# Spreading the own tokens' decays over the partitions by bfloat16 products instead of two DRAM broadcasts

## The diff under test

The decays of the own tokens no longer go to DRAM. Their logarithms are written four times side by side, so that one transpose puts them on 4 x 32 partitions; ScalarE takes the exponential, and VectorE splits the float32 numbers into three bfloat16 pieces that add up to them exactly, on three of the four groups of partitions. For each head one product of a 0/1 column, repeated 128 times, with the pieces puts the head's row on all 128 partitions in PSUM (32 products, four to a bank, `spread_decays`), from where the scan reads it. The identity rows that the scan adds move from a PSUM bank to SBUF. The carried decays still go over DRAM, on their own semaphore, behind the same weight loads as before but without a broadcast ahead of them. The warm-up products become 13 ahead of the transposes and read a constant that is there when the engines start, so that the fill by VectorE and the wait for it go. The table of banks is laid out anew, with eight more fills. The remaining calls of `spread_decays` (3 to 7), not shown, stand between `carried(0)` and `carried(3)`.

```diff
-WARM = (10, 2)
+WARM = (13, 2)
...
-        warm = sb("warm", [P, 512], BF16)
 
         v, e, u, c_, lnu, dt = (sb(n, [P, 2, HEADS]) for n in ("v", "e", "u", "c_", "lnu", "dt"))
-        neg, d_a = c_, lnu
-
-        decay_t = warm[0:HEADS, :].bitcast(F32).rearrange("h (s t) -> h s t", s=2)
+        neg, pre_a = c_, lnu[:, PRE, :]
+        own_a = sb("own_a", [P, 4, HEADS])
+
+        carried_t = sb("carried_t", [HEADS, P])
+        own_t = sb("own_t", [P, P])
+        own_rest = sb("own_rest", [P, P])
+        pieces = sb("pieces", [P, P], BF16)
+        spread = sb("spread", [P, HEADS], BF16)
+        eye = sb("eye", [P, 4, P])
...
-            def load_decays(n):
-
-                sp.wait_ge(decays_out, 2 * 16)
-                heads = slice(n * HEADS // 2, (n + 1) * HEADS // 2)
-                sp.dma_start(m[:, n * GROUPS // 2:(n + 1) * GROUPS // 2, :, :].rearrange("p d h t -> p (d h t)"),
-                             decay_rows[0, heads, :].rearrange("h t -> (h t)").partition_broadcast(P)).then_inc(decays_in[n], 16)
-
             def load_carried():
-                sp.wait_ge(decays_out, 2 * 16)
+                sp.wait_ge(carried_out, 16)
                 for a in range(2):
                     heads = slice(a * HEADS // 2, (a + 1) * HEADS // 2)
                     sp.dma_start(cp[HD * a:HD * a + HD, :, :].rearrange("p j t -> p (j t)"),
-                                 decay_rows[1, heads, :].rearrange("h t -> (h t)").partition_broadcast(HD)).then_inc(carried_in, 16)
+                                 decay_rows[heads, :].rearrange("h t -> (h t)").partition_broadcast(HD)).then_inc(carried_in, 16)
...
-            load_decays(0)
             load_wz(1)
             load_carried()
-            load_decays(1)
...
-                dve.wait_ge(decays_in[d * 2 // GROUPS], 16)
-                await_full(dve, "eye")
+                reached(dve, "eye_ready")
+                pb = await_full(dve, ("dec", d))
                 place = m[:, d, :, :].rearrange("p h t -> p (h t)")
-                made(dve.tensor_tensor_scan(place, place, bank[FILLS["eye"][0]][:, :], 0.0, ALU.mult, ALU.add), "scanned")
+                ins = dve.tensor_tensor_scan(place, pb[:, :], eye[:].rearrange("p h t -> p (h t)"), 0.0, ALU.mult, ALU.add)
+                is_free(ins, ("dec", d))
...
-                made(dve.memset(warm[:], 1.0), "warm_ready")
...
-                made(dve.scalar_tensor_tensor(d_a[:], dt[:], -1.0, exp_a.unsqueeze(1).to_broadcast([P, 2, HEADS]), ALU.mult, ALU.mult),
-                     "da_ready")
+                for part, place, copies in ((OWN, own_a[:], 4), (PRE, pre_a.unsqueeze(1), 1)):
+                    made(dve.scalar_tensor_tensor(place, dt[:, part, :].unsqueeze(1).to_broadcast([P, copies, HEADS]), -1.0,
+                                                  exp_a.unsqueeze(1).to_broadcast([P, copies, HEADS]), ALU.mult, ALU.mult), "da_ready")
...
+            def first_pieces():
+
+                reached(dve, "own_t_ready")
+                reached(dve, "first_zeroed")
+                made(dve.tensor_copy(pieces[:], own_t[:]), "piece_step")
+
+            def rest_of_first():
+                reached(dve, "piece_step", 1)
+                made(dve.tensor_tensor(own_rest[64:P, :], own_t[64:P, :], pieces[64:P, :], ALU.subtract), "piece_step")
+
+            def second_pieces():
+                reached(dve, "piece_step", 2)
+                made(dve.tensor_copy(pieces[64:P, :], own_rest[64:P, :]), "piece_step")
+
+            def rest_of_second():
+                reached(dve, "piece_step", 3)
+                made(dve.tensor_tensor(own_rest[96:P, :], own_rest[96:P, :], pieces[96:P, :], ALU.subtract), "piece_step")
+
+            def third_pieces():
+                reached(dve, "piece_step", 4)
+                made(dve.tensor_copy(pieces[96:P, :], own_rest[96:P, :]), "pieces_ready")
...
+            first_pieces()
             expert_hidden(1)
+            rest_of_first()
             prefix_weight()
+            second_pieces()
             tap(3, 1)
+            rest_of_second()
             tap(3, 2)
+            third_pieces()
             tap("bc", 3)
             tap(4, 1)
             tap(4, 2)
...
             def decays():
                 pb = await_full(act, "cum")
-                reached(act, "first_zeroed")
-                made(act.activation(decay_t.rearrange("h s t -> h (s t)")[:, 1:2 * P], pb[0:HEADS, P + 1:3 * P], ACT.Exp), "decay_t_ready")
-                reached(act, "decay_t_ready")
-                act.dma_start(decay_rows[0], decay_t[:, 0, :]).then_inc(decays_out, 16)
-
-                act.dma_start(decay_rows[1].rearrange("(a j) t -> j a t", a=2), decay_t[:, 1, :]).then_inc(decays_out, 16)
+                made(act.activation(carried_t[:], pb[0:HEADS, 2 * P:3 * P], ACT.Exp), "carried_t_ready")
+                made(act.activation(own_t[:, 1:P], pb[:, P + 1:2 * P], ACT.Exp), "own_t_ready")
+                reached(act, "carried_t_ready")
+
+                act.dma_start(decay_rows.rearrange("(a j) t -> j a t", a=2), carried_t[:]).then_inc(carried_out, 16)
                 is_free(act.activation(carry[:], pb[:, 0:HEADS], ACT.Exp), "cum")
...
-                pb = await_free(act, "eye")
                 act.wait_ge(loaded_a, 16)
-                is_full(act.activation(pb[:, :].rearrange("p (h t) -> p h t", h=4), ident.unsqueeze(1).to_broadcast([P, 4, P]), ACT.Copy), "eye")
+                made(act.activation(eye[:], ident.unsqueeze(1).to_broadcast([P, 4, P]), ACT.Copy), "eye_ready")
...
-                reached(pool, "scanned", d + 1)
+                await_read(pool, ("dec", d))
...
+            def place_spread():
+                pool.wait_ge(loaded_c, 16)
+                made(pool.tensor_copy(spread[:], small["spread"]), "spread_ready")
...
-                reached(pe, "da_ready")
-                pe.matmul(pb[:, 0:HEADS], small["tri_after"], d_a[:, PRE, :], start=True, stop=True)
-                pe.transpose(pb[0:HEADS, P:2 * P], d_a[:, OWN, :], ident)
-                ins = pe.matmul(pb[0:HEADS, 2 * P:3 * P], d_a[:, OWN, :], small["tri_upto"], start=True, stop=True)
+                reached(pe, "da_ready", 2)
+                pe.matmul(pb[:, 0:HEADS], small["tri_after"], pre_a, start=True, stop=True)
+                pe.transpose(pb[:, P:2 * P], own_a[:].rearrange("p c h -> p (c h)"), ident)
+                ins = pe.matmul(pb[0:HEADS, 2 * P:3 * P], own_a[:, 0, :], small["tri_upto"], start=True, stop=True)
                 is_full(ins, "cum")
+
+            def spread_decays(d):
+
+                pb = await_free(pe, ("dec", d))
+                reached(pe, "spread_ready")
+                reached(pe, "pieces_ready")
+                for n in range(4):
+                    head = 4 * d + n
+                    ins = pe.matmul(pb[:, n * P:n * P + P], spread[:, head:head + 1].to_broadcast([P, P]), pieces[:], start=True, stop=True)
+                is_full(ins, ("dec", d))
...
             def open_clock_gate(n):
+                some = nc.const_aps.tensor(1.0, [P, 512], BF16)
                 for _ in range(n):
-                    pe.matmul(bank[7][:, :], warm[:, 0:P], warm[:], start=True, stop=True)
-
-            reached(pe, "warm_ready")
+                    pe.matmul(bank[7][:, :], some[:, 0:P], some, start=True, stop=True)
+
             open_clock_gate(WARM[0])
...
             transpose_x(0)
+            spread_decays(0)
             expert_block(0)
             gate_z(0)
+            spread_decays(1)
             match_bc()
             transpose_x(1)
             project_x(7)
+            spread_decays(2)
             expert_block(3)
...
+        "spread": np.tile(np.eye(HEADS, dtype=f32), (4, 1)) * (np.arange(P) // HEADS != 1).astype(f32)[:, None],
```

More of the change, by code:

```diff
@@ L45 @@
           ("wgate", KH * NE))
-PACK_C = (("tri_after", P), ("tri_upto", P), ("has_prefix", 1), ("iota", NE), ("d_col", CT), ("mnorm", CT), ("ln2", KH))
+PACK_C = (("tri_after", P), ("tri_upto", P), ("has_prefix", 1), ("iota", NE), ("d_col", CT), ("mnorm", CT), ("ln2", KH),
+          ("spread", HEADS))
 X_ORDER = (0, 1, "bc", 2, 3, 4, 5, 6, 7)
@@ L60 @@
 FILL_ORDER = (
[L61 to L66, removed]
[3 rows of a table removed]
-     (("mdown", 1), 4), (("mht", 2), 7), (("mht", 3), 1)])
+    [(("x", 1), 0), (("xr", 0), 1), (("xr", 1), 2), ("xn", 3), ("dt", 4), ("gate", 5), (("x", "bc"), 6),
+     (("x", 0), 7), (("x", 2), 1), (("x", 4), 2), (("x", 3), 3), ("cum", 4), (("g", 1), 5), (("up", 1), 7),
+     (("x", 6), 4), (("z", 1), 0), (("x", 5), 1), (("xt", 0, PRE), 5), (("xt", 0, OWN), 7), (("dec", 0), 3),
+     (("g", 0), 6), (("up", 0), 2), (("z", 0), 0), ("sb", 5), (("dec", 1), 7), (("xt", 1, PRE), 1),
+     (("xt", 1, OWN), 6), (("x", 7), 3), (("g", 3), 5), (("dec", 2), 0), (("up", 3), 7), (("cy", 0), 1),
+     (("z", 2), 6), (("dec", 3), 5), (("cy", 1), 4), (("ht", 0), 2), (("xt", 2, PRE), 0), (("dec", 4), 1),
```

(25 more changed lines are left out.)

## The program it belongs to

```python
xn = layernorm(x)
s = attn(xn)                 # mamba2 block and a dense MLP, below
g = silu(experts(xn))        # top 2 of 8 experts, and a shared one
out = x + s * g

# inside attn, for 32 heads of 64 rows, 64 states, L = 256 tokens:
dt = softplus(xn @ dt_proj.T + dt_bias)
A = -exp(A_log)
def step(h, inp):
    x_t, dt_t, B_t, C_t = inp
    dA = exp(A[None, :] * dt_t)
    h = dA[..., None, None] * h + dt_t[..., None, None] * x_t[..., None] * B_t[:, None, None, :]
    y = einsum('bhps,bs->bhp', h, C_t) + D[None, :, None] * x_t
    return h, y
y = rmsnorm(scan(step) * silu(z)) @ out_proj.T
h = x + y
attn = h + (silu(gate(h)) * up(h)) @ mlp_out.T
```

## Where the time went without the edit

| | before |
|---|---|
| time, slowest core, median of 3 runs | 93.81 us (92.52 to 93.89) |
| span of the profiled execution, slowest core (core 7) | 91.9 us |
| spans of cores 0 to 7 | 89.3, 86.1, 85.5, 91.1, 90.5, 85.1, 85.7, 91.9 us |
| TensorE busy, of the span | 85.8 us (93%) |
| VectorE / ScalarE / GpSimd busy | 54.3 / 49.8 / 34.7 us |
| DMA moved | 19.00 MB, mean 207 GB/s |
| broadcasts m<-decay_rows | 2 of 1024 KB, 13.7 us from issue to landing |
| broadcasts cp<-decay_rows | 2 of 512 KB, 16.2 us from issue to landing |
| warm-up products before the first transposes | 10, from 1.46 us; first transposes at 6.69 us on core 7, at 5.77 us on core 5 |

### Profiler output for the unedited kernel

The page is one execution under the profiler, slowest core; times in us unless marked ns, Lnnn a source line. Parts: engine busy times, 40 slices in busy tenths (PEclk is TensorE's granted clock), DMA queues, the critical chain, the costliest instruction groups (busy, mean ns, idle before and its releaser), DMA issues.

```text
span 91.9 us, 1496 instructions; the slowest of 8 cores (85.1 to 91.9 us)
## 1 busy us (share of the span) xinstructions
PE 85.8 (93%) x489; PEld 69.3 (75%) x489; DVE 54.3 (59%) x129; ACT 49.8 (54%) x116; POOL 34.7 (38%) x33
## 2 busy tenths in 40 slices
PE   3969999999979999999998999999999999999970
PEld 1317987888738987896995698967888988887960
DVE  2263100199991998899409999997073039942331
ACT  2202200477159999983990499545994079225310
POOL 0050000000005055566700999999965200643300
PEclk9999999999999999999999999999999999999999
DMA  1969999999510998999989999989992000000001
GB/s 14 293 154 237 334 349 360 303 322 327 211 57 11 293 225 273 205 178 193 164 289 412 415 365 317 318 294 360 432 392 111 0 0 0 0 0 0 7 0 57
DMA packets 4406, 19.00 MB, mean 207 GB/s; under 512 B 496, under 2 KB 1456, under 8 KB 3248
## 3 DMA queue, kind: packets, MB, share of 16 engines
q1 hardware_dynamic: 4016, 18.64, 66.6%
q10 hardware_dynamic: 384, 0.28, 0.9%
HBM read 18.75 MB, written 0.16 MB: 206 GB/s over the span
## 4 chain that ended last, share of the span: by engine, by line
PE 63%; DMA 25%; DVE 4%; SPq 3%; issue 1%; POOL 1%; ACT 0%; ACTq 0%; DVEq 0%
DMA cp<-decay_rows 19%; PE bank L961 14%; PE bank L1054 8%; PE bank L1078 7%; PE bank L997 5%; PE bank L1035 4%; PE bank L1095 4%; DMA x_sb<-in_x 4%; PE bank L1114 3%; DMA decay_rows<-warm 2%; PE bank L1025 2%; PE bank L1098 2%; SPq L283 2%; PE bank L987 2%; PE bank L1009 2%; PE bank L949 2%
## 5 line engine op out<-in xcount | busy, mean ns | idle before, releaser
L864 POOL TENSOR_TENSOR acc<-acc,last_tap 128x506 f32<-128x506 f32 x6 | 7.6, 1261 | 32.2 <-DVE acc L345 32.2
L345 DVE SCALAR_TENSOR_TENSOR acc<-bank,pack_b,acc 128x255 f32<-128x255 f32 (+2 forms) x36 | 15.0, 473 | 7.8 <-ACT acc L658 7.0
L961 PE MATMUL bank<-xrT,wx_sb 128*128 128x256 f32 x68 | 18.4, 433 | 0.0
L961 PEld LDWEIGHTS bank<-xrT,wx_sb 128*128 128x128 f32 x68 | 14.8, 222 | 2.6
L997 PE MATMUL bank<-wgu_sb,xr 128*128 128x352 f32 x40 | 13.0, 464 | 0.5 <-ACT carry L750 0.5
L658 ACT ACTIVATE acc<-bank,pack_b 128x256 f32<-128x256 f32 x16 | 8.9, 567 | 6.5 <-PE bank L961 6.4
L869 POOL TENSOR_TENSOR m<-m,s_own 128x512 f32<-128x512 f32 x8 | 10.1, 1272 | 1.6 <-DVE m L361 1.0
L997 PEld LDWEIGHTS bank<-wgu_sb,xr 128*128 128x128 f32 x40 | 7.1, 190 | 4.4 <-ACT carry L750 1.1
L361 DVE TENSOR_TENSOR_SCAN m<-m,bank 128x512 f32<-128x512 f32 x8 | 9.5, 1206 | 0.0
L987 PEld LDWEIGHTS bank<-xrT,wz_sb 128*128 128x128 f32 x64 | 7.6, 192 | 0.3
L987 PE MATMUL bank<-xrT,wz_sb 128*128 128x128 f32 x64 | 7.8, 275 | 0.0
(11 more groups left out here) (127 smaller groups left out, 135.6 us busy)
## 6 DMA issues: line engine op xcount, KB each, us to landing
wgu_sb<-in_wgu SPq DMA_DIRECT2D x5, 704.0 KB, 17.3
wz_sb<-in_wz SPq DMA_DIRECT2D x2, 1024.0 KB, 14.0
m<-decay_rows SPq DMA_DIRECT2D x2, 1024.0 KB, 13.7
wo_sb<-in_wo SPq DMA_DIRECT2D x2, 1024.0 KB, 22.8
mi_sb<-in_mi SPq DMA_DIRECT2D x2, 1024.0 KB, 32.2
wd_sb<-in_wd SPq DMA_DIRECT2D x1, 1792.0 KB, 29.8
wx_sb<-in_wx SPq DMA_DIRECT2D x3, 512.0 KB, 9.7
cp<-decay_rows SPq DMA_DIRECT2D x2, 512.0 KB, 16.2
```

The lines of the kernel that those rows point to most:

```text
L345: ins = dve.scalar_tensor_tensor(a, pb[:, jj * SEQ:jj * SEQ + SEQ - s], conv_w[:, tile, TAPS - 1 - s:TAPS - s], a, ALU.mult, ALU.add)
L864: made(pool.tensor_tensor(place, place, last_tap_place(unit)[:, :, TAPS - 1:SEQ], ALU.add), "last_tap_ready")
L961: ins = pe.matmul(pb[:, jj * SEQ:jj * SEQ + SEQ], w[:, k, jj * P:jj * P + P], xrT[:, k, :], start=(k == 0), stop=(k == KH - 1))
```

## Forecast, written ahead of the run

TensorE, busy 93% of the slowest core's span, was taken as the bound. Undisturbed cores at 85.1 to 86.1 us plus products, warm-up and late tokens gave 88.6 us, 3.3 us less; from 93.81 us that is 90.5 us, range 88.2 to 93.0.

## Timing with the edit

New time over old: 0.973, so faster.

| | before | after |
|---|---|---|
| time, slowest core, median of 5 | 93.55 us (92.52 to 93.89) | 90.83 us (90.59 to 92.10) |
| ratio after / before | | 0.973, 95% interval 0.966 to 0.979 |
| spans of cores 0 to 7 in the profiled execution | 89.3, 86.1, 85.5, 91.1, 90.5, 85.1, 85.7, 91.9 us | 87.7, 87.6, 87.9, 88.0, 87.5, 90.2, 88.0, 88.6 us |
| DMA moved | 19.00 MB | 16.90 MB |

The kernel became 2.7% faster. The profiled execution of after is the slowest of its five (92.10 us): its core 5 lost TensorE's clock early. In the other four every core lies between 87.3 and 88.8 us.

What follows compares the result with a forecast made beforehand.

Steps and rivals of the forecast that it cites:

- the wait for the carried decays would vanish: On core 4, likewise 0 and 3, TensorE waits 2.8 us for a bank until the carried decays land; expected to vanish.
- the 4 us forecast from 1 MB at 250 GB/s: DMA queue: taking 1 MB of broadcast from ahead of the carried decays was to save about 4 us.
- the new warm-up would give a slow core 4.9 us back: Core 7, transposes through projections: 17.3 us against 12.4 us; thirteen warm-up products were to close the 0.8 us gap before them.
- the 32 products would cost 64 ns each, 2.0 us: On TensorE, all in its order: 32 added products priced like the 16 small existing ones, 64 ns each, 2.0 us.
- the splitting would fall where VectorE has slack: On VectorE: splitting the decays into pieces, about 1 us, was to fall in slack.
- the slowest core would come to 88.6 us: Span of the slowest core: about 88.6 us instead of 91.9, 3.3 us less.
- 0.4 and 0 to 0.9 us: Added to an undisturbed core's span: 0.4 us of warm-up and up to 0.9 us for late arrival of the tokens.

## Afterwards

### Why the prediction was right, and where a step of it was wrong

**The main cause.** The kernel is 2.7% faster (93.55 to 90.83 us, ratio 0.966 to 0.979) because the carried decays no longer land late. Before, they stood in the DMA queue behind a 1 MB broadcast and 1 MB of weights, and both of these waited for ScalarE's store of the decays. The later half of their transfer took 17.5 us on four of the eight cores; TensorE waited 0.5 to 2.8 us for it, and on one of them it then ran for a while at a granted clock of 0.50, which cost 1.7 us more. After, it takes 7.5 to 9.6 us, and no core waits. With the two broadcasts put back at their old places, and nothing reading them, the changed kernel took 96.0 us; with the same 2 MB issued behind the carried decays, where the weights do not wait either, it took 90.5 to 91.0 us.

**That the wait for the carried decays would vanish: right.** It is gone on every core. But the prediction gave three grounds as one: 2 MB less in all, 1 MB of it ahead, and a queue that stalls. The bytes behind the carried decays are free (90.5 to 91.0 us with both broadcasts there). Of the other two neither was enough alone. The stall of the weights put back alone made the landing up to 14.7 us and the time stayed at 90.92 us, as a landing of 14.1 us had cost nothing before either. And in the kernel before, with the weights moved ahead of the stall and the 1 MB broadcast still ahead of the carried decays, these landed after 10.9 to 13.9 us and no core waited for them (most waited for the broadcast instead). It took both to reach 17.5 us. That the transfer shortens by some 9 us, not the 4 us forecast from 1 MB at 250 GB/s, fits the rate of 190 GB/s at full busy share while the broadcasts ran, and the stall.

**That the new warm-up would give a slow core 4.9 us back: wrong, and the step that failed.** One core of the profile before ran its first transposes in 1.09 instead of 0.67 us and its projections in 12.59 instead of 9.60 us, and the prediction put that down to a gap of 0.8 us behind the warm-up. With the old warm-up on the changed kernel, a core with a gap of 1.53 us ran its transposes in 0.67 us, all eight ran the projections in 9.60 to 9.73 us, and the time was 90.54 us, the same as with the new one. The new warm-up on the kernel before gave 94.3 and 94.7 us, beside 93.2 us. Nor did the thirteen products close the gap: they ended at 5.1 to 6.3 us, and on four cores 0.3 to 0.9 us of waiting for the tokens remained. And with the new warm-up in place a core of the changed kernel still lost its clock early: after waits of 0.9 us for tokens and 0.9 us for weights the granted clock was 0.59 and 0.56 from 10 to 14 us, its projections took 11.42 us, and that execution was the slowest of five (92.10 us). So the warm-up change is worth nothing that was measured, and the slow start of before was not cured by it. What set that start off stays open. The forecast survived this because the slow core was one of four: the other three, at 89.3 to 91.1 us, would have set the end without it.

**That the 32 products would cost 64 ns each, 2.0 us: right mechanism, slightly over.** They took 55 ns, 1.76 us. From the end of the cumulative sums to the end of the span, an undisturbed core took 66.3 us before (18.78 to 85.1) and 68.4 us after (19.28 to 87.7), 2.1 us more. That is 1.76 us of products, 0.6 us less since a wait of 0.3 us and its surroundings in the first expert block went, and 0.9 us more around the first products.

**That the splitting would fall where VectorE has slack: wrong, by most of those 0.9 us.** The last piece was ready at 27.89 us and the first product began at 28.03 us, 1.12 us behind the start of the transposes ahead of it, where the next work had begun 0.88 us behind it before. The expert block behind the products took 0.5 us longer (2.85 against 2.36 us), with 0.7 us in which its weight load waited for a bank that VectorE's convolution steps free; these steps come later by the splitting, about 1 us of work between them. The saving in the first block, which the prediction did not have either, made up for most of it.

**That the slowest core would come to 88.6 us: right.** It was 88.5 to 88.8 us in four executions. The sum works since every core now runs like an undisturbed one plus the products. To meet it within 0.2 us was partly luck: its terms, 85.1 to 86.1 us plus 2.0, 0.4 and 0 to 0.9 us, leave it anywhere from 87.5 to 89.4 us, and the 0.9 us lost and 0.6 us saved on the way were not in it. The time lies 2.0 to 2.2 us above the slowest span, as it did before, which is why a prediction of 90.5 us met 90.83 us.

**Missed altogether:** that a wait in the middle also takes the clock. The prediction priced the wait only by its length; on the core with 2.6 us of waiting eight products took 4.06 instead of 2.37 us, and the same fall followed on three cores, after waits of 2.2 to 2.7 us, when the broadcasts were put back. It did no harm to the sum, which started from undisturbed cores.

### What to carry to other kernels

On several cores the slowest sets the time: look at the spans of all of them, find what the late cores wait for, and price a change as "undisturbed core plus added work", even if it makes every undisturbed core slower (here by 2.1 us). In one DMA queue ask what stands ahead of the transfer that someone waits for, bytes and waits together, not how many bytes move in all; and test a second part of a change by itself before crediting it, as the warm-up here.

### What the runs showed of the hardware that was not expected

- In the kernel before, while partition broadcasts of 8 KB rows from DRAM ran, the DMA engines moved 170 to 200 GB/s at a busy share of 1.0; with the weight loads right after them it was 350 to 414 GB/s at the same share. Only the rates were seen, not why.
- A 16 KB store took 5.2 to 8.8 us under weight loads, and 2.25 us on core 7 of before, which stored some 5 us later than the others (25.4 us, against 20.1 to 20.5 us), when the loads ahead had thinned out. Here the cost of a round trip over DRAM went with the traffic around it.
- In the Trainium skill, "DMA: Bandwidth & Descriptors", section "Two DMAs through the same engine are not ordered", descriptors of one queue of one DMA engine start in order. The runs are in line with that: behind a broadcast the carried decays landed up to 17.7 us after their issue when the broadcasts were put back, and ahead of both up to 12.1 us.
- Over all the runs, waits of 2.1 to 3.3 us in mid-kernel were followed by a granted clock of 0.50 on nine cores; waits of 2.1, 2.3, 2.8 and 3.8 us on four others were not. The length of the wait alone does not decide it. And on core 7 of the kernel before 44 products took 12.59 instead of 9.60 us while the records gave a granted clock of 1.00.
